# A four-image attention block on one core: the first image loaded in halves of columns and normalised in three pieces

## The chip, the cores and the metric

The kernel runs on one core of one Trainium2 chip. The metric is the time of the program on the device in microseconds; the figure to compare is the median of several runs.

## What is computed

The input `x` is four images of 256 channels and 32 x 32 pixels. It is first normalised over 32 groups of 8 channels (mean and variance over the 8 channels and all pixels). The first 128 channels then go through attention with four heads, a projection and a batch normalisation over images and pixels; the other 128 pass; the result is added to `x`.

```python
g = _gn(x)                                   # 32 groups of 8 channels
x_attn, x_skip = g[:, :128].reshape(B, 128, N), g[:, 128:]
qkv = einsum('oc,bcn->bon', w_qkv, x_attn)   # q, k, v: 4 heads of 32
attn = softmax(einsum('bhdn,bhdm->bhnm', q, k) * 32 ** -0.5)
out = einsum('bhnm,bhdm->bhdn', attn, v)
out = einsum('oc,bcn->bon', w_proj, out)
out = (out - mean) * rsqrt(var + 1e-5) * gamma + beta   # over images and pixels
return x + concatenate([out, x_skip], axis=1)
```

## The kernel before, in words

The channels lie on the 128 partitions, the 1024 pixels of an image along the columns, all in fp32. Each engine's instructions are written by hand in one block for each engine, with semaphores between them; an engine works through its block in order. SP and ACT also issue the transfers, each on its own queue.

The start is a chain for the first image. SP (lines 296 to 298) and ACT (394 to 396) each load two quarters of the image's columns, 128 partitions x 256 columns, on semaphores `x_first[0..3]`. SP then loads the Q, K and V weights (299), ACT the projection's weights, gamma and beta (397 to 399). SP waits for `x_first[1]`, its own second quarter (301), before it issues the seven loads of the other images and of the other channels (302 to 305).

DVE takes channel statistics of the four quarters in the order 0, 2, 1, 3, as they come from the two queues (`first_stats`, 816 to 822), and aggregates them (838). PE forms the means over each group of 8 channels by products with a constant matrix (`group_means`, 573 and 574): first the means, then, with what DVE makes of them (853), the variances. DVE adds the epsilon (867), POOL takes the root (368), DVE refines it in a Newton step (829 to 831) and normalises the image into `xn` in two pieces of 512 columns (882, called at 946 and 947).

PE fills its waits with products that nobody reads (`keep_busy`, 558): `WARM` = 10 of them ahead of the first mean product, 2 between the mean products, and 6 behind the four turns of the weights (694). An fp32 product shows as two passes in the trace, so ten products are 20 instructions. ACT copies the turned weights out (401).

Then PE makes the first image's Q and K in six pieces listed in `FIRST` (223 to 228; `make_first`, 599): K of columns 0 to 127, Q of 0 to 255, Q of 256 to 511, K of 128 to 511, and the second half of each. Four of them come before the first score product (652). Each waits for as many pieces of `xn` as it reads (597). DVE and ACT copy them out of the accumulators (901, 465). V (612) follows a step later.

From there the loop over 4 images x 2 halves of queries x 8 chunks of keys runs in steps: PE makes the scores of a step (652), ACT the exponentials (457), PE the weighted sum (668), DVE adds the exponentials up (920), and between steps PE takes in the Q, K, V of the next image, the projection, and sums. At the end come the batch normalisation, the residual and the stores. The other images' channel statistics (`channel_stats`, 808 to 814) and normalisations (`normalise`, 877) stand between DVE's additions; `make_qk` and `make_v` wait for `xn_ready` with a count that starts at the number of pieces of the first image (585, 607).

Of the kernel before, what the change touches and what calls it, by code (L numbers as in the profile page):

```python
# [11 lines left out]
P = 128  # L12
# [4 lines left out]
BANK = 512  # L17
# [2 lines left out]
V_FIRST = (12, 13)  # L20
V_LATER = (10, 11)
PIECES = 2
WARM = 10
WARM_MEANS = (2, 6)
QUARTER = 256
LEAST, MOST = 1e-15, 1e15
DMA = 16
RING = 8
# [5 lines left out]
def conv_attention(nc: bass.Bass, x, w_qkv, w_proj, gamma, beta, out):  # L34
    B, C, H, W = x.shape
    N = H * W
# [3 lines left out]
    NH = N // BANK  # L40
# [6 lines left out]
    x_d = x.rearrange("b (t c) h w -> b t c (h w)", t=T)  # L47
    out_d = out.rearrange("b (t c) h w -> b t c (h w)", t=T)

    with ExitStack() as ctx:  # L50
        def sb(name, shape, dt=F32):
            return ctx.enter_context(nc.sbuf_tensor(name, shape, dt))
# [4 lines left out]
        def sem(name):  # L57
            return ctx.enter_context(nc.semaphore(name))

        x_sb = sb("x_sb", [P, T, B, N])  # L60
# [7 lines left out]
        half = sb("half", [P, T * B])  # L68
        gb = sb("gb", [P, 2])
        stats = sb("stats", [P, T * B, NH, 6])  # L70
        stats_first = sb("stats_first", [P, N // QUARTER, 6])
        mv = sb("mv", [P, T * B, 2])
        means = sb("means", [P, 2, 2, 2 * T * B])
        g_mean = sb("g_mean", [P, T * B])
# [41 lines left out]
        ps_full = banks[:, 6]  # L116

        x_in = [[sem(f"x_in{t}{b}") for b in range(B)] for t in range(T)]
        x_first = [sem(f"x_first{q}") for q in range(N // QUARTER)]
        w_in = sem("w_in")  # L120
        gb_in = sem("gb_in")
        const_made = sem("const_made")
# [9 lines left out]
        xn_ready = sem("xn_ready")  # L132
# [56 lines left out]
        def wait(eng, semaphore, value):  # L189

            if value > 0:
                eng.wait_ge(semaphore, value)
# [17 lines left out]
        def needs_maxima(eng):  # L210
# [9 lines left out]
        PIECE = ((0, 0), (1, 0), (1, 1), (0, 1))  # L220


        FIRST = ((1, slice(0, P), 0),
                 (0, slice(0, BANK // 2), 1),
                 (0, slice(BANK // 2, BANK), 2),
# [27 lines left out]
        for b in range(B):  # L253
            f = b * NH
# [36 lines left out]
        LAST_COLS = [slice(i * BANK // PIECES, (i + 1) * BANK // PIECES) for i in range(PIECES)]  # L291
        LAST_SUMS = [home("last", 0, i)[:, 0:BANK // PIECES] for i in range(PIECES)]

        @block.sync
        def _(sp):
            for q in range(2):
                cols = slice(q * QUARTER, (q + 1) * QUARTER)
                sp.dma_start(x_sb[:, 0, 0, cols], x_d[0, 0][:, cols]).then_inc(x_first[q], DMA)
            sp.dma_start(w_rows[:, 0:3, :], w_qkv.rearrange("(j o) c -> o j c", j=3)).then_inc(w_in, DMA)

            sp.wait_ge(x_first[1], DMA)
            for t in range(T):
                for b in range(B):
                    if t or b:
                        sp.dma_start(x_sb[:, t, b], x_d[b, t]).then_inc(x_in[t][b], DMA)

            def turn_sums(f):

                wait(sp, sums_taken, f + 1)
                sp.dma_start(sums_c[:, f % NH], sums[0:P:D]).then_inc(sums_in, DMA)  # L310

            def store_reciprocals(f):

                wait(sp, rec_done, f + 1)
                wait(sp, rec_in, f * DMA)
                sp.dma_start(rec_d.rearrange("h (i e) -> (h i) e", e=SC), rec_c[:, f % NH]).then_inc(rec_out, DMA)

            def spread_reciprocals(f):

                wait(sp, rec_out, (f + 1) * DMA)  # L320
                wait(sp, o_ready, f)
                sp.dma_start(rec[:], rec_d.unsqueeze(1).to_broadcast([HEADS, D, BANK])).then_inc(rec_in, DMA)

            for f in range(B * NH - 1):
                turn_sums(f)
                store_reciprocals(f)
                spread_reciprocals(f)
                if f >= 4:


                    wait(sp, rec_in, (f + 1) * DMA)
                    for b in ((f - 4,) if f < B * NH - 2 else (B - 2, B - 1)):
                        wait(sp, skip_done, b + 1)
                        sp.dma_start(out_d[b, 1], x_sb[:, 1, b]).then_inc(out_sent, DMA)
            turn_sums(B * NH - 1)
            for f in range(B * NH):
                b, n = divmod(f, NH)

                sp.wait_ge(res_ready, f + 1)
                sp.dma_start(out_d[b, 0][:, n * BANK:(n + 1) * BANK], y_sb[:, f, :]).then_inc(out_sent, DMA)  # L340
            sp.wait_ge(out_sent, (B + B * NH) * DMA)
# [49 lines left out]

        @block.scalar
        def _(act):
            for q in range(2, 4):
                cols = slice(q * QUARTER, (q + 1) * QUARTER)
                act.dma_start(x_sb[:, 0, 0, cols], x_d[0, 0][:, cols]).then_inc(x_first[q], DMA)
            act.dma_start(w_rows[:, 3, :], w_proj).then_inc(w_in, DMA)
            act.dma_start(gb[:, 0:1], gamma.rearrange("(c o) -> c o", o=1)).then_inc(gb_in, DMA)
            act.dma_start(gb[:, 1:2], beta.rearrange("(c o) -> c o", o=1)).then_inc(gb_in, DMA)
# [70 lines left out]
            for b in range(B):  # L470
                f = b * NH
# [48 lines left out]
            with act.If(needs_maxima(act)):  # L520
                with act.Fori(0, B) as b:
# [3 lines left out]
                    with act.Fori(0, MC) as c:  # L525
                        i = b * MC + c
# [19 lines left out]
        def _(pe):  # L546
# [33 lines left out]
            def make_qk(b, i):  # L580

                j, n = PIECE[i]
                dst = home("qk", b, i)
                bank_free("qk", b, i)
                wait(pe, xn_ready, b + 2)
                for strip in STRIPS:
                    made = nc.tensor.matmul(dst[strip], w_T[:, j, strip], xn[:, n * BANK:(n + 1) * BANK], start=True,  # L587
                                            stop=True)
                made.then_inc(qk_done, 1)

            def make_first(i):

                j, cols, at = FIRST[i]
                dst = home("first", 0, 5) if at is None else banks[:, at]
                if at is None:
                    bank_free("first", 0, 5)
                wait(pe, xn_ready, 2 if cols.start >= BANK else 1)
                for strip in STRIPS:
                    made = nc.tensor.matmul(dst[strip, 0:cols.stop - cols.start], w_T[:, j, strip], xn[:, cols],  # L599
                                            start=True, stop=True)  # L600
                made.then_inc(qk_done, 1)

            def make_v(b, n):

                dst = home("v", b, n)
                bank_free("v", b, n)
                wait(pe, xn_ready, b + 2)
                for i in range(MC // NH):
                    m = n * MC // NH + i
                    for c, strip in enumerate(STRIPS):  # L610
                        keys = slice(m * P + c * D, m * P + (c + 1) * D)
                        made = nc.tensor.matmul(dst[strip, i * P:(i + 1) * P], xn[:, keys], w_T[:, 2, :],  # L612
                                                start=True, stop=True)
                made.then_inc(v_done, 1)
# [88 lines left out]
            for s in range(B * STEPS):  # L703
# [7 lines left out]
                what, b, i = extra[s][:3] if s in extra else (None, 0, 0)  # L711
# [17 lines left out]
            for s in steps:  # L729
                wait(pe, exp_done, exps[s + 1])  # L730
                for i in range(PIECES):
                    made = last_part(probs[:, s % RING], LAST_COLS[i], LAST_SUMS[i], s == steps[0], s == steps[-1])
# [11 lines left out]
            for i, cols in enumerate(LAST_COLS):  # L744
                wait(pe, o_ready, last_f + i + 1)
                for strip in STRIPS:
                    made = nc.tensor.matmul(home("y", B - 1, 1)[strip, cols], w_T[:, 3, strip], o_last[:, cols],
                                            start=True, stop=True)
# [7 lines left out]
            with pe.If(needs_maxima(pe)):  # L756
                with pe.Fori(0, B) as b:
                    pe.wait_ge(full_xn, b + 1)
                    for j in range(2):
# [3 lines left out]
                        for n in range(NH):  # L763
                            cols = slice(n * BANK, (n + 1) * BANK)
# [34 lines left out]
        def _(dve):  # L799
            links = [0]  # L800

            def link(ins):

                links[0] += 1
                ins.then_inc(dve_done, 1)
                dve.wait_ge(dve_done, links[0])

            def channel_stats(i):

                t, b = divmod(i, B)  # L810
                dve.wait_ge(x_in[t][b], DMA)
                for n in range(NH):
                    made = nc.vector.bn_stats(stats[:, i, n, :], x_sb[:, t, b, n * BANK:(n + 1) * BANK])  # L813
                return made

            def first_stats():


                for q in (0, 2, 1, 3):
                    dve.wait_ge(x_first[q], DMA)  # L820
                    made = nc.vector.bn_stats(stats_first[:, q, :], x_sb[:, 0, 0, q * QUARTER:(q + 1) * QUARTER])
                return made

            def newton(r, var, root, tmp, width):
# [8 lines left out]
            def group_statistics(i):  # L833

                cols = NORMED[i]
                for c in range(cols.start, cols.stop):
                    src = stats[:, c] if c else stats_first[:]
                    made = nc.vector.bn_aggr(mv[:, c, :], src.rearrange("p n s -> p (n s)"))
                made.then_inc(stats_ready, 1)

            def group_deviations(i):
# [35 lines left out]
            def normalise(b, cols=slice(0, N)):  # L877

                wait(dve, v_done, b * NH)
                if b:  # L880
                    wait(dve, qk_done, len(FIRST) + (b - 1) * 4)
                nc.vector.tensor_scalar(xn[:, cols], x_sb[:, 0, b, cols], g_mean[:, b:b + 1], rstd[:, b:b + 1],
                                        ALU.subtract, ALU.mult).then_inc(xn_ready, 1)
# [54 lines left out]
                wait(dve, y_ready, f + 1)  # L938
                return nc.vector.bn_stats(y_stats[:, f, :], y_sb[:, f, :])  # L939

            link(first_stats())
            group_statistics(0)
            group_deviations(0)
            group_variances(0)
            group_roots(0)
            for n in range(NH):
                normalise(0, slice(n * BANK, (n + 1) * BANK))
            take_first(1)
            take_first(3)
            channel_stats(1)  # L950
# [137 lines left out]
```

## Time and profile before

| what | value |
|---|---|
| median of 3 runs | 196.03 us (195.88 to 197.74) |
| profiled execution | 196.21 us |
| its span, first to last instruction | 194.5 us |
| busy, share of the span | PE 92%, DVE 86%, ACT 80%, POOL 5% |
| chain that ended last | PE 62%, DVE 18%, DMA 8%, issue 6%, ACT 3% |

The span is the profiled execution from the first instruction to the last; 1.7 us of its time lie around it. PE is TensorE's products and PEld its weight loads, which overlap with them; DVE, ACT, POOL and SP are VectorE, ScalarE, GpSimd and SyncE; SPq and ACTq are their queues, where transfers are issued. A busy PE is not a PE at its peak, since its products are pipelined and their ends are modelled: two passes that follow each other overlap in the list. The chain is followed back from the last instruction, at each step to what released it. Times in a timeline count from the start of the span.

### The profile page before, as it was taken

How to read it: one execution, taken by the hardware profiler on the slowest of the kernel's cores; microseconds unless marked ns; L12 is line 12 of the kernel's file. 1: busy time of each engine (PE TensorE's matmuls, PEld its weight loads, DVE VectorE, ACT ScalarE, POOL GpSimd, SP SyncE). 2: the span in 40 equal slices, each digit the busy share in tenths (PEclk: the TensorE clock that was granted, in tenths of full speed). 3: DMA queues.
4: the chain of work that ended last, by engine and by line, in shares of the span. 5: the costliest groups of instructions: out<-in, count | busy, mean ns of one | idle time of the engine just before them, and what ended most of it. 6: DMA issues, size and time to landing. Idle time of an engine off the chain costs nothing.

```text
span 194.5 us, 5104 instructions
## 1 busy us (share of the span) xinstructions
PE 178.1 (92%) x2172; PEld 51.6 (27%) x2172; DVE 167.2 (86%) x172; ACT 155.6 (80%) x211; POOL 9.0 (5%) x21
## 2 busy tenths in 40 slices
PE   7999999999999999999999999999899989999200
PEld 7824322223322221242222221241121212132100
DVE  2569999879999999597998986999998979986774
ACT  2158889989899898988898988989988997992383
POOL 4100050000000000000000002000000000000400
PEclk9999999999999999999999999999999999999855
DMA  5891000000100010000100010001300022015037
GB/s 161 302 408 53 0 0 3 0 5 13 50 0 5 0 30 29 0 5 5 54 3 2 3 56 0 6 4 37 127 3 2 7 85 80 2 48 225 3 136 301
DMA packets 7155, 10.95 MB, mean 56 GB/s; under 512 B 2780, under 2 KB 3804, under 8 KB 7132
## 3 DMA queue, kind: packets, MB, share of 16 engines
q1 hardware_dynamic: 6412, 10.28, 14.5%
q10 hardware_dynamic: 720, 0.33, 0.6%
q8 instruction: 18, 0.29, 0.6%
q14 instruction: 5, 0.04, 0.1%
HBM read 6.29 MB, written 4.25 MB: 54 GB/s over the span
## 4 chain that ended last, share of the span: by engine, by line
PE 62%; DVE 18%; DMA 8%; issue 6%; ACT 3%; POOL 1%; ACTq 0%; DVEq 0%; POOLq 0%
PE banks L652 24%; PE banks L668 20%; DVE acc L920 9%; PE banks L587 5%; DMA rec<-rec_d 5%; DVE y_sb L1065 3%; PE banks L558 3%; DMA rec_d<-rec_c 2%; PE banks L612 2%; PE banks L679 2%; PE banks L599 2%; PE banks L622 2%; ACT probs L457 2%; DVE x_sb L894 1%; DVE y_stats L939 1%
## 5 line engine op out<-in xcount | busy, mean ns | idle before, releaser
L457 ACT ACTIVATE probs<-banks 128x1024 f32<-128x1024 f32 (+2 forms) x148 | 125.4, 908 | 18.7 <-PE banks L652 16.7
L920 DVE TENSOR_TENSOR acc<-acc,probs 128x2048 f32<-128x2048 f32 x46 | 105.1, 2284 | 6.3 <-ACT probs L457 5.8
L652 PE MATMUL banks<-qk 32*64 32x512 f32 x1024 | 71.3, 612 | 0.0
L668 PE MATMUL banks<-probs,v_T 128*32 128x512 f32 x512 | 67.8, 604 | 0.0
L652 PEld LDWEIGHTS banks<-qk 32*64 32x64 f32 x1024 | 15.0, 129 | 45.2 <-ACT probs L457 34.9
L668 PEld LDWEIGHTS banks<-probs,v_T 128*32 128x32 f32 x512 | 10.4, 108 | 50.9 <-ACT probs L457 28.4
L920 DVE TENSOR_TENSOR acc<-probs 128x2048 f32<-128x2048 f32 x8 | 18.3, 2282 | 4.2 <-ACT probs L457 4.2
L587 PE MATMUL banks<-xn,w_T 128*32 128x512 f32 x96 | 12.5, 592 | 0.0
L368 POOL TENSOR_TENSOR r<-g_var,half 128x1 f32<-128x1 f32 (+2 forms) x3 | 4.5, 1486 | 113.1 <-DVE g_var L867 113.1
L813 DVE BATCH_NORM_STATS2 stats<-x_sb 128x6 f32<-128x512 f32 x14 | 9.0, 682 | 0.0
L622 PE MATMUL banks<-o_n,w_T 128*32 128x512 f32 x56 | 7.3, 595 | 1.5 <-DVE o_n L934 1.5
L612 PEld LDWEIGHTS banks<-w_T,xn 128*32 128x32 f32 x256 | 7.2, 110 | 5.1 <-issue 4.2
L612 PE MATMUL banks<-w_T,xn 128*32 128x128 f32 x256 | 8.5, 273 | 0.1
L934 DVE TENSOR_TENSOR o_n<-o_raw,rec 128x512 f32<-128x512 f32 x7 | 4.8, 686 | 3.5 <-DMA rec<-rec_d 3.4
L558 PE MATMUL banks<-busy 128*128 128x128 f32 x36 | 6.8, 363 | 1.0 <-POOL busy L345 1.0
L679 PE MATMUL banks<-acc,ones 128*32 128x512 f32 x56 | 7.3, 592 | 0.0
L408 ACT COPY qk<-banks 128x512 f32<-128x512 f32 x12 | 7.2, 597 | 0.0
L1065 DVE TENSOR_TENSOR y_sb<-y_sb,x_sb 128x512 f32<-128x512 f32 x8 | 5.5, 692 | 1.5 <-ACT y_sb L542 1.4
L542 ACT ACTIVATE y_sb<-y_sb,bn 128x512 f32<-128x512 f32 x8 | 5.7, 799 | 1.3 <-DVE bn L1032 1.3
L558 PEld LDWEIGHTS banks<-busy 128*128 128x128 f32 x36 | 6.3, 269 | 1.0 <-POOL busy L345 1.0
L442 ACT COPY y_sb<-banks 128x512 f32<-128x512 f32 x7 | 4.2, 606 | 1.3 <-PE banks L622 1.3
L587 PEld LDWEIGHTS banks<-xn,w_T 128*32 128x32 f32 x96 | 3.1, 110 | 7.2 <-issue 6.9
(83 smaller groups left out, 77.6 us busy)
## 6 DMA issues: line engine op xcount, KB each, us to landing
x_sb<-in_x SPq DMA_DIRECT2D x7, 512.0 KB, 7.3
out<-x_sb SPq DMA_DIRECT2D x4, 512.0 KB, 2.7
out<-y_sb SPq DMA_DIRECT2D x8, 256.0 KB, 2.1
rec<-rec_d SPq DMA_DIRECT2D x7, 256.0 KB
x_sb<-in_x ACTq DMA_DIRECT2D x2, 128.0 KB, 3.2
x_sb<-in_x SPq DMA_DIRECT2D x2, 128.0 KB, 3.0
w_rows<-in_L_conv_w_qkv SPq DMA_DIRECT2D x1, 192.0 KB, 3.2
sums_c<-sums SPq DMA_DIRECT2D x8, 8.0 KB
```

The costliest lines, as they stand in the source:

```text
L408: nc.scalar.copy(qk[:, b % 2, j, n * BANK:(n + 1) * BANK], home("qk", b, i)).then_inc(qk_by_act, 1)
L457: nc.scalar.activation(probs[:, s % RING, h:h + len(at)], banks[:, at[0]:at[-1] + 1], ACT.Exp, scale=SCALE).then_inc(exp_done, 1)
L558: nc.tensor.matmul(banks[:, 0, 0:P], busy[:], busy[:], start=True, stop=True)
L587: made = nc.tensor.matmul(dst[strip], w_T[:, j, strip], xn[:, n * BANK:(n + 1) * BANK], start=True, stop=True)
L612: made = nc.tensor.matmul(dst[strip, i * P:(i + 1) * P], xn[:, keys], w_T[:, 2, :], start=True, stop=True)
L622: made = nc.tensor.matmul(dst[strip], w_T[:, 3, strip], o_n[:], start=True, stop=True)
L652: made = nc.tensor.matmul(banks[wide, into[h]], qk[rows, b % 2, 1, keys], qk[rows, b % 2, 0, n * BANK:(n + 1) * BANK], start=True, stop=True)
L668: made = nc.tensor.matmul(ps_o[rows], v_T[:, b % 2, m, rows], probs[:, s % RING, h], start=(m == 0), stop=(m == MC - 1))
L679: made = nc.tensor.matmul(dst[h * D:(h + 1) * D], ones[:], acc[:, n, h], start=True, stop=True)
L813: made = nc.vector.bn_stats(stats[:, i, n, :], x_sb[:, t, b, n * BANK:(n + 1) * BANK])
L920: nc.vector.tensor_tensor(acc[:, n], old, probs[:, s % RING], ALU.add).then_inc(add_done, 1)
L1065: nc.vector.tensor_tensor(y_sb[:, f, :], y_sb[:, f, :], x_sb[:, 0, b, n * BANK:(n + 1) * BANK], ALU.add)\
```

## The change

The first image is loaded by a function that SP and ACT share: each loads its own 64 partitions, in two transfers of 512 columns, and both count on the same semaphore of a half, so that a half is there at 2 x 16. The statistics of the first image are taken by `channel_stats` like those of the others, in two instructions of 512 columns that wait for a half each, and aggregated over 2 x 6 numbers in place of 4 x 6. SP issues the seven other loads when the first half is there from both queues. The first image is normalised in pieces of 256, 256 and 512 columns, and the counts that wait for `xn_ready` follow. Ahead of the first mean product stand 8 unread products in place of 10.

```diff
-WARM = 10
+WARM = 8
...
-        x_first = [sem(f"x_first{q}") for q in range(N // QUARTER)]
+        x_first = [sem(f"x_first{n}") for n in range(NH)]
...
+        FIRST_COLS = (slice(0, BANK // 2), slice(BANK // 2, BANK), slice(BANK, N))
...
+        def first_image(eng, rows):
+            for n in range(NH):
+                cols = slice(n * BANK, (n + 1) * BANK)
+                eng.dma_start(x_sb[rows, 0, 0, cols], x_d[0, 0][rows, cols]).then_inc(x_first[n], DMA)
...
-            for q in range(2):
-                cols = slice(q * QUARTER, (q + 1) * QUARTER)
-                sp.dma_start(x_sb[:, 0, 0, cols], x_d[0, 0][:, cols]).then_inc(x_first[q], DMA)
+            first_image(sp, slice(0, P // 2))
...
-            sp.wait_ge(x_first[1], DMA)
+            sp.wait_ge(x_first[0], 2 * DMA)
...
-            for q in range(2, 4):
-                cols = slice(q * QUARTER, (q + 1) * QUARTER)
-                act.dma_start(x_sb[:, 0, 0, cols], x_d[0, 0][:, cols]).then_inc(x_first[q], DMA)
+            first_image(act, slice(P // 2, P))
...
-                wait(pe, xn_ready, 2 if cols.start >= BANK else 1)
+                wait(pe, xn_ready, 1 + sum(cols.stop > piece.stop for piece in FIRST_COLS))
...
             def channel_stats(i):
                 t, b = divmod(i, B)
-                dve.wait_ge(x_in[t][b], DMA)
+                if i:
+                    dve.wait_ge(x_in[t][b], DMA)
                 for n in range(NH):
+                    if not i:
+                        dve.wait_ge(x_first[n], 2 * DMA)
                     made = nc.vector.bn_stats(stats[:, i, n, :], x_sb[:, t, b, n * BANK:(n + 1) * BANK])
...
-            for n in range(NH):
-                normalise(0, slice(n * BANK, (n + 1) * BANK))
+            for cols in FIRST_COLS:
+                normalise(0, cols)
```

On DVE, at the start of its program before (`stats_first` holds the quarters' statistics, `mv` mean and variance of each channel, `nt` the Newton step's parts):

```order
L821 BN_STATS stats_first<-x_sb 128x6 [waits x_first0]
L821 BN_STATS stats_first<-x_sb 128x6 [waits x_first2]
L821 BN_STATS stats_first<-x_sb 128x6 [waits x_first1]
L821 BN_STATS stats_first<-x_sb 128x6 [waits x_first3]
L838 BN_AGGR mv<-stats_first 128x2 [waits dve_done]
...
L882 TENSOR_SCALAR xn<-x_sb,g_mean,rstd 128x512 [waits dve_done]
L882 TENSOR_SCALAR xn<-x_sb,g_mean,rstd 128x512
L901 COPY qk<-banks 128x256 [waits qk_done]
```

And on DVE at the same place after:

```order
L819 BN_STATS stats<-x_sb 128x6 [waits x_first0]
L819 BN_STATS stats<-x_sb 128x6 [waits x_first1]
L835 BN_AGGR mv<-stats 128x2 [waits dve_done]
...
L879 TENSOR_SCALAR xn<-x_sb,g_mean,rstd 128x256 [waits dve_done]
L879 TENSOR_SCALAR xn<-x_sb,g_mean,rstd 128x256
L879 TENSOR_SCALAR xn<-x_sb,g_mean,rstd 128x512
L898 COPY qk<-banks 128x256 [waits qk_done]
```

Four statistics of a quarter each, on four semaphores, are now two of a half each, on two; the normalisation is one instruction longer.

On PE, at the start of its program before (`busy` is the matrix of the unread products):

```order
L558 MATMUL banks<-busy 128x128 [waits busy_made]
L558 MATMUL banks<-busy 128x128 x9
L573 MATMUL banks<-mv,centre 128x1 [waits stats_ready,const_made]
L574 MATMUL banks<-mv,group_avg 128x1
L558 MATMUL banks<-busy 128x128 x2
L574 MATMUL banks<-spread,group_avg 128x1 [waits stats_ready]
```

And on PE at the same place after:

```order
L561 MATMUL banks<-busy 128x128 [waits busy_made]
L561 MATMUL banks<-busy 128x128 x7
L576 MATMUL banks<-mv,centre 128x1 [waits stats_ready,const_made]
L577 MATMUL banks<-mv,group_avg 128x1
L561 MATMUL banks<-busy 128x128 x2
L577 MATMUL banks<-spread,group_avg 128x1 [waits stats_ready]
```

The order is the same; two products fewer stand ahead of the first wait for the statistics.

## Rows read from the trace of the kernel before

**Rows 1.** Busy time, share of the span and instructions of each engine.
```profile
PE 178.1 (92%) x2172; PEld 51.6 (27%) x2172; DVE 167.2 (86%) x172; ACT 155.6 (80%) x211; POOL 9.0 (5%) x21
```
**Rows 2.** Chain that ended last, 0 to 30 us: start us, us, what.
```profile
1.04 4.63 PE banks L558 x20
...
5.80 0.50 PE banks L573 x2
...
8.72 0.56 DVE xn L882
```
**Rows 3.** Timeline, 0 to 30 us: start, us, engine, line, instruction, idle time before it.
```profile
4.59 3.23 SPq L305 DMA_DIRECT2D x_sb<-in_x  x7
4.60 0.75 DVE L821 BATCH_NORM_STATS2 stats_first<-x_sb 128x6 f32<-128x256 f32 x2 [0.42 <-DMA x_sb<-in_x]
5.39 0.26 DVE L838 BATCH_NORM_AGGREGATE mv<-stats_first 128x2 f32<-128x24 f32 x1
...
6.16 0.36 PE L574 MATMUL banks<-mv,group_avg 128*128 128x1 f32 x2
...
6.38 0.69 PE L558 MATMUL banks<-busy 128*128 128x128 f32 x4
...
6.91 0.37 PE L574 MATMUL banks<-spread,group_avg 128*128 128x1 f32 x2
...
7.14 0.63 PE L694 MATMUL banks<-ident,w_rows 128*128 128x128 f32 x4
...
7.61 1.50 PE L558 MATMUL banks<-busy 128*128 128x128 f32 x12
...
9.41 1.94 PE L599 MATMUL banks<-xn,w_T 128*32 128x128 f32 x32 [0.29 <-DVE xn L882]
...
10.32 0.42 DVE L901 COPY qk<-banks 128x256 f32<-128x256 f32 x1 [0.61 <-PE banks L599]
...
11.27 1.12 PE L652 MATMUL banks<-qk 32*64 32x512 f32 x16
...
11.88 1.28 DVE L813 BATCH_NORM_STATS2 stats<-x_sb 128x6 f32<-128x512 f32 x2
```
**Rows 4.** Lines 298, 396, 397: issue ns min/median/max, first and last start; us to landing.
```profile
L298 SPq DMA_DIRECT2D x_sb<-in_x x2: 388/398/408, 0.8 to 1.2; - x2
...
DMA to landing us min/median/max: 2.6/3.0/3.3
...
L396 ACTq DMA_DIRECT2D x_sb<-in_x x2: 407/430/454, 0.8 to 1.2; - x2
...
DMA to landing us min/median/max: 2.8/3.2/3.6
...
L397 ACTq DMA_DIRECT2D w_rows<-in_L_conv_w_proj x1: 453/453/453, 1.7 to 1.7; - x1
...
DMA to landing us min/median/max: 3.9/3.9/3.9
```
**Rows 5.** Stretches of 0.5 us: PE busy, granted clock, DMA share, GB/s.
```profile
2.50:3.00 0.50, 0.50 (x4) 1.00 0.91 303
...
7.50:8.00 0.50, 0.50 (x7) 1.00 0.99 401
```
**Rows 6.** DVE by line and form: busy us, mean ns of one | idle before.
```profile
L813 DVE BATCH_NORM_STATS2 stats<-x_sb 128x6 f32<-128x512 f32 x14 | 9.0, 682 | 0.0
...
L882 DVE TENSOR_SCALAR xn<-x_sb,g_mean,rstd 128x1024 f32<-128x1024 f32 x3 | 2.4, 794 | 0.0
...
L882 DVE TENSOR_SCALAR xn<-x_sb,g_mean,rstd 128x512 f32<-128x512 f32 x2 | 1.0, 544 | 0.0
L838 DVE BATCH_NORM_AGGREGATE mv<-stats 128x2 f32<-128x12 f32 x7 | 0.8, 171 | 0.1
...
L838 DVE BATCH_NORM_AGGREGATE mv<-stats_first 128x2 f32<-128x24 f32 x1 | 0.3, 262 | 0.0
```
**Rows 7.** Stretches: busy us of PE, PEld, DVE, ACT, POOL; clock, DMA share, GB/s.
```profile
1.04:4.83 3.79, 3.79 (x17) 3.79 (x18) 0.98 (x3) 1.28 (x1) 1.85 (x7) 1.00 0.71 206
4.83:5.70 0.87, 0.85 (x4) 0.55 (x3) 0.79 (x3) 0.00 (x0) 0.00 (x0) 1.00 0.13 22
```

More of the change, by code:

```diff
@@ L22 @@
 PIECES = 2
-WARM = 10
+WARM = 8
 WARM_MEANS = (2, 6)
-QUARTER = 256
 LEAST, MOST = 1e-15, 1e15
@@ L70, in conv_attention @@
         stats = sb("stats", [P, T * B, NH, 6])
-        stats_first = sb("stats_first", [P, N // QUARTER, 6])
         mv = sb("mv", [P, T * B, 2])
@@ L584, in make_qk @@
                 bank_free("qk", b, i)
-                wait(pe, xn_ready, b + 2)
+                wait(pe, xn_ready, b + len(FIRST_COLS))
                 for strip in STRIPS:
@@ L606, in make_v @@
                 bank_free("v", b, n)
-                wait(pe, xn_ready, b + 2)
+                wait(pe, xn_ready, b + len(FIRST_COLS))
                 for i in range(MC // NH):
@@ L810, in channel_stats @@
                 t, b = divmod(i, B)
-                dve.wait_ge(x_in[t][b], DMA)
+                if i:
+                    dve.wait_ge(x_in[t][b], DMA)
                 for n in range(NH):
+                    if not i:
+                        dve.wait_ge(x_first[n], 2 * DMA)
                     made = nc.vector.bn_stats(stats[:, i, n, :], x_sb[:, t, b, n * BANK:(n + 1) * BANK])
[L814 to L821, printed above, removed]
                 return made
@@ L836, in group_statistics @@
                 for c in range(cols.start, cols.stop):
-                    src = stats[:, c] if c else stats_first[:]
-                    made = nc.vector.bn_aggr(mv[:, c, :], src.rearrange("p n s -> p (n s)"))
+                    made = nc.vector.bn_aggr(mv[:, c, :], stats[:, c].rearrange("p n s -> p (n s)"))
                 made.then_inc(stats_ready, 1)
@@ L939, in y_statistics @@
                 return nc.vector.bn_stats(y_stats[:, f, :], y_sb[:, f, :])
-            link(first_stats())
+            link(channel_stats(0))
             group_statistics(0)
```

## The prediction

> **What bounds the kernel now.** I read the page's table of busy time first, then the chain that ended last, then the start of the program as a timeline, and last the landing times of the loads. The table shows no free engine: PE 92%, DVE 86%, ACT 80% of 194.5 us [rows 1]. The change touches nothing in the middle. All that it edits lies before the first score product (line 652), at 11.27 us [rows 3]. So the question is whether these 11 us are serial, and whether time won there reaches the end. The chain answers the first: from 1.04 us it goes through the unread products (line 558), the mean products (573, 574), small steps of DVE and POOL and the first normalisation (882) [rows 2] to the Q/K products (599) and the scores [rows 3]. The start of what follows is set by what came before; the loads of the other images don't set it, for DVE turns to the next image at 11.88 without an idle moment ahead of it [rows 3]. So a microsecond won ahead of line 599 should be a microsecond at the end, and little is there to be won.
>
> **The transfers.** 512 KB of the first image move before as after; the pieces of a row are 1 KB now and 2 KB after. Before, SP's second transfer is issued at 1.2 us and lands 3.3 us later, at 4.5 to 4.6; ACT's at 1.2 + 3.6 = 4.8 [rows 4]. DVE starts its second pair of statistics at 4.60, on SP's quarter, and ACT's later landing is hidden behind the first of the two [rows 3]. After, one instruction needs both parts of a half, so it starts at 4.8 less x, where x is what the larger pieces bring. No row has 2 KB pieces. Bounds: in 1 KB pieces the core gets 303 GB/s, with the 4 KB rows of the later loads 401 [rows 5]; 512 KB take 1.73 us at the first and 1.31 at the second, so x is at most 0.42. Below: the two queues' second landings stand 0.3 apart, and if the half comes by that much later again, x is -0.3. I take 0.11: 2 KB is nearer to the row of 1 KB.
>
> **The statistics.** Before, the second pair runs 4.60 to 5.35 (0.75 us for two of 256 columns), and the aggregation over 24 numbers takes 0.262 and ends at 5.65 [rows 3, 6]. After: start 4.80 - 0.11 + 0.02 = 4.71, one of 512 columns 0.682, an aggregation over 12 numbers 0.171 [rows 6], with the same 0.04 between: end 5.60. That is 0.05 us earlier; with the ends of x it lies between 0.36 earlier and 0.36 later.
>
> **The unread products.** Each is two passes of PE; the first ten fill 1.04 to 5.67 [rows 2], so PE came free as late as the statistics (5.65). Eight end at about 4.83. Taken alone the removal is worth nothing, since the mean products wait for DVE; it only keeps PE from holding back statistics that come before 5.67. What it adds is a hole: PE is idle from 4.83 to about 5.7, where before it was busy for 0.85 of 0.87 us [rows 7]. I cost the hole at nothing in the likeliest case; what it costs if that is wrong is the first rival.
>
> **The normalisation.** PE's first Q/K products need 256 columns in place of 512. The row for 512 is 0.544 us, that for 1024 is 0.794 [rows 6], so 512 columns more cost 0.25 and the fixed part is 0.29; 256 columns come to 0.42 by that line. Bounds: 0.27 if it halves, 0.54 if it does not shrink. I take 0.42, the line of the two rows: the first product starts 0.12 us earlier. The two pieces of now end 1.00 after the first starts, one piece 0.544, so they follow each other by 0.46 [rows 6]; for 256 columns that is 0.33 by the same slope. So piece two is ready 0.75 after the first starts, piece three at 0.33 + 0.33 + 0.54 = 1.2, about 9.9 us. The 32 passes of line 599 take 1.94 us [rows 3] and only the latter part of them needs piece two, so it is in time; DVE's next copy waits for PE to about 10.15 (10.32 now [rows 3]), so the third instruction is hidden there. The twelve unread passes end at 9.11 [rows 3], 0.05 less after, and piece one reaches PE at 9.2: PE is not in the way.
>
> **SP's wait.** The seven big loads waited for SP's second quarter (issue at 4.59 [rows 3]). They now wait for the first half from both queues, 0.8 + 2.8 = 3.6 us [rows 4]. Behind that wait stand only these loads and then the turned sums of much later. The loads are not waited for, as shown, so earlier brings nothing. On SP's queue they stand behind the first image; on ACT's they may press on w_proj, which landed at 1.7 + 3.9 = 5.6 [rows 4] and is needed for the turned weights at 7.14 [rows 3]. That is 1.5 us of cover, and the price without it is in the second rival.
>
> **The sum.** 0.05 (statistics) + 0.12 (normalisation) = 0.17 us, all on the path. The profiled execution took 196.21 us, its span 194.5 and 1.7 around it; it becomes 196.04. It stood 0.18 above the median of the runs shown, 196.03, so the median becomes 195.86; I say 195.9. A measurement here can tell about 1%, 2 us: this is no change.
>
> **Rivals.**
>
> *The hole delays PE's faster clock (slower).* Up to 5.67 us twenty unread passes take 4.63 us (0.23 each), after 7.61 twelve take 1.50 (0.125) [rows 3]. So PE begins at the lower of its two levels, 1.2 GHz, and reaches 2.4 at about 6 us, amid the mean products: the first two of these take 0.50 us, the next two 0.36 [rows 2, 3]. (The granted clock reads 1.00 in the first stretch too [rows 7]; the passes have to tell.) Ahead of that rise stood 4.6 us without a hole. If the hole makes the rise late, the work grows by the rates above: the first pair of group averages 0.36 to 0.50, four unread passes 0.69 to 0.93, the second pair 0.37 to 0.50, together 0.5 us; the turned weights 0.63 to 0.93 and the twelve passes 1.50 to 2.78, together 1.6 [rows 3]. Less the 0.3 us that PE idles ahead of line 599 now, that line starts 1.8 us later: 197.8. With a rise halfway through the twelve it is about half, 196.9. The point from which it decides is 7.6 us: a rise before that costs at most 0.5. Were the level low through the Q/K products too (1.94 us), 199 is reached. For it: the hole falls just ahead of the present rise. Against it: the products return after 0.9 us, and the idle 0.29 us ahead of line 599 leaves the level alone.
> The Trainium skill, "TensorE: Matmul & The Clock Gate", section "Part 1: The HAM clock gate", says that the throttled state is the default and that activity releases it; by that rule less activity ahead of the rise speaks against this change. The trace agrees in that the rise follows sustained products; no run so far shows it with a hole.
>
> *Nothing is won.* Waiting for the slower of two queues eats the normalisation's gain, or the early loads press on w_proj. With x at -0.3 the statistics come 0.36 later, against 0.12 won: 196.3. If w_proj came 2 us later, at 7.6, the turned weights and the twelve passes (0.63 and 1.50, overlapping by 0.16) would end at 9.6 and line 599 start 0.2 later: 196.2. The cover of 1.5 us speaks against the second.
>
> *The larger pieces do more.* With x at 0.42 the statistics come 0.36 earlier, and with the normalisation halved 0.27 more: 195.4. Against it: the mean products would then run wholly at the lower level, and the unread passes would be in the way.
>
> **Chances.** My case 0.47, the late clock 0.27 (0.18 of it within 1%, 0.09 above), nothing won 0.16, more won 0.10. Faster by over 1% would need 2 us out of 11, for which nothing speaks: 0.02, out of the last case. Slower by over 1%: 0.09. Within: 0.89. The range must take in most of the late clock: 195.3 to 197.5; my case alone 195.6 to 196.2.
>
> **What would show it.** DVE: two statistics of 512 columns, the second at about 4.7, the aggregation ended at 5.6; three pieces of xn from 8.67; the first Q/K product at about 9.25 (9.41 now); the first score at 11.1 (11.27 now). PE: the eight unread products end at 4.83, the mean products start at 5.7 and their second pair already takes 0.36, the twelve passes 1.50. It is wrong if the twelve take over 2 us (late clock), if the second statistics start after 4.9, or if the shift at the first score is not there at the end.

## The result, and the profile after

The changed kernel takes 198.56 us (median of 6 executions, 198.0 to 200.07), the kernel before 196.18 in the same series; the ratio is 1.0106 (95% interval 1.006 to 1.0152). It is slower by about 1%, and outside the range of 195.3 to 197.5. The ratios here and below leave out executions over 1.5% above the fastest of their kernel, five of 212 to 441 us among them (one of e1, one of e10, three of the kernel before) for which the record shows no cause; the medians are of all executions.

The profiled execution took 200.07 us, the slowest of the six. Its timeline, in the columns of [rows 3]:

```profile
0.79 1.21 SPq L299 DMA_DIRECT2D x_sb<-in_x  x2
...
1.05 3.78 PE L561 MATMUL banks<-busy 128*128 128x128 f32 x16 [1.05 <-POOL busy L350]
...
4.13 0.69 DVE L819 BATCH_NORM_STATS2 stats<-x_sb 128x6 f32<-128x512 f32 x1 [4.13 <-DMA x_sb<-in_x]
5.83 0.69 DVE L819 BATCH_NORM_STATS2 stats<-x_sb 128x6 f32<-128x512 f32 x1 [1.01 <-DMA x_sb<-in_x]
6.56 0.21 DVE L835 BATCH_NORM_AGGREGATE mv<-stats 128x2 f32<-128x12 f32 x1
...
6.92 0.56 PE L576 MATMUL banks<-mv,centre 128*128 128x1 f32 x2 [2.09 <-DVE mv L835]
...
7.34 0.56 PE L577 MATMUL banks<-mv,group_avg 128*128 128x1 f32 x2
...
7.76 1.20 PE L561 MATMUL banks<-busy 128*128 128x128 f32 x4
...
9.04 1.09 PE L697 MATMUL banks<-ident,w_rows 128*128 128x128 f32 x4
...
9.93 2.73 PE L561 MATMUL banks<-busy 128*128 128x128 f32 x12
...
10.61 1.19 DVE L879 TENSOR_SCALAR xn<-x_sb,g_mean,rstd 128x256 f32<-128x256 f32 x3
...
12.59 1.93 PE L602 MATMUL banks<-xn,w_T 128*32 128x128 f32 x32
```

Read it against [rows 3] from the top. The second statistics start at 5.83 (4.60 before, 4.71 forecast), so the aggregation ends at 6.77, 1.12 us later than before. PE is done with its unread products at 4.83 and idle for 2.09 us, not 0.9. The mean products then take 0.56 us for two (0.50 and 0.36 before), four unread passes 1.20 (0.69), the turned weights 1.09 (0.63) and the twelve passes 2.73 (1.50): PE is at its lower level up to 12.5 us, where before it had risen at 6.1 (the passes tell it; the granted clock reads 1.00 in this stretch too). The first Q/K product starts at 12.59 against 9.41. That is 3.18 us, and it splits along the chain: 1.12 up to the end of the aggregation; 0.77 from there to the start of `xn` (3.84 us against 3.07); 1.29 from `xn` to the first product (1.98 against 0.69), all of it behind the twelve passes.

The first of DVE's additions is late by 3.18 us too, and so is every one up to 151 us, within 0.02, but for two at 97 and 100 us (2.98). Then 0.4 us come on top, behind one small transfer, and 0.2 more near the end, ahead of ACT's first step on line 545. SP's queue after, and the same place before:

```profile
154.55 0.32 SPq L321 DMA_DIRECT2D rec_d<-rec_c  x1
157.98 0.53 SPq L327 DMA_DIRECT2D rec<-rec_d  x1
```

```profile
151.35 0.32 SPq L316 DMA_DIRECT2D rec_d<-rec_c  x1
154.35 0.54 SPq L322 DMA_DIRECT2D rec<-rec_d  x1
```

The second row waits for the landing of the first: 3.4 us against 3.0, where the other transfers of this line take 1.4, but for one at about 90 us (2.4 and 3.1). What lengthens it is shown at the end.

The issue and landing of the first image's transfers, which answer to [rows 4], and DVE's forms, which answer to [rows 6]:

```profile
L299 SPq DMA_DIRECT2D x_sb<-in_x x2: 573/574/575, 0.8 to 1.4; - x2
L299 ACTq DMA_DIRECT2D x_sb<-in_x x2: 580/721/862, 0.8 to 1.4; - x2
...
DMA to landing us min/median/max: 2.8/3.3/4.4
```

```profile
L879 DVE TENSOR_SCALAR xn<-x_sb,g_mean,rstd 128x256 f32<-128x256 f32 x2 | 0.7, 412 | 0.0
...
L835 DVE BATCH_NORM_AGGREGATE mv<-stats 128x2 f32<-128x12 f32 x1 | 0.2, 209 | 0.0
```

To issue a transfer of 64 partitions takes 0.57 to 0.86 us against 0.39 to 0.45 for one of 128, and the last lands 4.4 us after its issue against 3.6. By the packets of the trace it is ACT's part that is late: the pieces of SP's queue end at 3.85 us and those of ACT's at 5.04, against 4.13 and 4.31 before. The piece of 256 columns takes 0.412 us, as worked out from the other two lengths.

### The profile page after: what moved, and what is told of

It reads as the page before. It is cut to its first block, busy times and chain, and to the rows that moved or that the text cites. A ratio compares the mean times of both kernels' runs of the same rounds, so it can differ in the third digit from the quotient of the medians.

```text
span 198.2 us, 5095 instructions
## 1 busy us (share of the span) xinstructions
PE 179.9 (91%) x2168; PEld 53.0 (27%) x2168; DVE 167.1 (84%) x171; ACT 155.8 (79%) x211; POOL 9.0 (5%) x21
## 4 chain that ended last, share of the span: by engine, by line
PE 61%; DVE 17%; DMA 11%; issue 6%; ACT 3%; POOL 1%; ACTq 0%; SPq 0%; DVEq 0%; POOLq 0%
PE banks L655 23%; PE banks L671 20%; DVE acc L917 9%; PE banks L590 5%; DMA rec<-rec_d 5%; DVE y_sb L1062 3%; DMA rec_d<-rec_c 2%; DMA x_sb<-in_x 2%; PE banks L615 2%; PE banks L682 2%; PE banks L602 2%; PE banks L625 2%; ACT probs L460 2%; PE banks L561 2%; DVE x_sb L891 1%
## 5 line engine op out<-in xcount | busy, mean ns | idle before, releaser
L819 DVE BATCH_NORM_STATS2 stats<-x_sb 128x6 f32<-128x512 f32 x16 | 10.3, 685 | 5.1 <-DMA x_sb<-in_x 5.1
L590 PE MATMUL banks<-xn,w_T 128*32 128x512 f32 x96 | 12.5, 592 | 0.0
L561 PE MATMUL banks<-busy 128*128 128x128 f32 x32 | 7.7, 429 | 1.0 <-POOL busy L350 1.0
L561 PEld LDWEIGHTS banks<-busy 128*128 128x128 f32 x32 | 7.1, 332 | 1.0 <-POOL busy L350 1.0
```

The costliest lines, as they stand in the source:

```text
L561: nc.tensor.matmul(banks[:, 0, 0:P], busy[:], busy[:], start=True, stop=True)
```

## The experiments

Theory A: a hole in PE's work ahead of the mean products, a time in which PE has nothing to do, delays the rise of its clock, and the late transfers make the hole larger. The rivals: the late transfers alone did it; or something else did. One table for all runs; it has the profiled execution's end of the first aggregation, start of the first Q/K product, time of the twelve passes (e9 has eighteen there), and the time from the issue of `rec_d<-rec_c` at about 151 us to that of the transfer that waits for its landing. The kernel before ran beside each series, at medians of 195.62 to 195.85.

| run | median, us | ratio (interval) | stats end | Q/K | twelve | landing |
|---|---|---|---|---|---|---|
| before | | | 5.65 | 9.41 | 1.50 | 3.0 |
| after | 198.56 | 1.0106 (1.006 to 1.0152) | 6.77 | 12.59 | 2.73 | 3.4 |
| e1 before, 8 products | 197.73 | 1.0024 (0.9981 to 1.0066) | 5.62 | 11.48 | 2.77 | 2.9 |
| e2 after, 13 | 195.17 | 0.9954 (0.992 to 0.9988) | 6.54 | 10.01 | 1.50 | 1.4 |
| e3 transfers alone, 10 | 197.78 | 1.0083 (1.0043 to 1.0123) | 6.26 | 10.77 | 2.76 | 3.2 |
| e4 three pieces alone, 10 | 195.51 | 0.9974 (0.9942 to 1.0006) | 5.39 | 8.87 | 1.50 | 3.3 |
| e5 e2, loads later | 195.24 | 0.9973 (0.9957 to 0.999) | 6.16 | 10.05 | 1.50 | 1.6 |
| e6 e2, halves of 128 | 194.99 | 0.9955 (0.9934 to 0.9977) | 5.63 | 9.11 | 1.50 | 1.4 |
| e7 quarters, pieces, 13 | 194.99 | 0.9959 (0.9938 to 0.998) | 5.44 | 9.34 | 1.50 | 1.4 |
| e8 before, 13 | 194.79 | 0.9957 (0.9936 to 0.9978) | 5.40 | 9.31 | 1.50 | 1.4 |
| e9 before, 3 more later | 195.11 | 0.997 (0.9938 to 1.0003) | 5.56 | 9.48 | - | 1.4 |
| e10 before, 6 | 197.89 | 1.0054 (1.0013 to 1.0095) | 5.61 | 10.84 | 2.14 | 3.3 |
| e11 e6, 12 | 195.56 | 0.9982 (0.9954 to 1.0011) | 5.70 | 9.17 | 1.50 | 3.4 |
| e12 e7, 12 | 195.63 | 0.998 (0.9958 to 1.0003) | 5.51 | 9.23 | 1.50 | 3.5 |
| e13 after, 10 | 197.13 | 1.0051 (1.0016 to 1.0086) | 6.59 | 10.06 | 1.50 | 3.2 |
| e14 after, quarters back | 197.16 | 1.0018 (0.9979 to 1.0058) | 5.59 | 10.69 | 2.00 | 2.8 |

**e1, the smaller hole alone.** The kernel before with

```diff
-WARM = 10
+WARM = 8
```

> The kernel before with 8 unread products ahead of the mean products in place of 10, and nothing else. The transfers stay, so the statistics end at 5.65 us and PE idles from 4.83 to 5.7. Theory A (a hole of 0.9 us is enough to delay the rise of PE's clock): the twelve unread passes take 2 to 2.8 us in place of 1.50, the first Q/K product starts at 10.3 to 11.2 us in place of 9.41, the time is 197.0 to 198.0. Rival B (the late transfers alone did it, a short hole is harmless): first Q/K product at 9.4, twelve passes 1.5 us, 196.2.

In the profiled execution the first Q/K product came at 11.48, later still than theory A has it, but the ratio is the same as before within its interval: eleven of the twelve executions run from 195.38 to 199.18, and one took 300.51. By itself it settles nothing.

**e2, no hole.** The changed kernel with

```diff
-WARM = 8
+WARM = 13
```

> The changed kernel with 13 unread products in place of 8: the 26 passes last until about 7.0 us, so PE has no hole ahead of the mean products, while the transfers and the three pieces of the normalisation stay. Theory A (hole delays the clock): the rise comes at about 6 us as before, the twelve passes take 1.5 us, the first Q/K product comes at 10.4 us (1.1 late for the transfers, 0.1 early for the normalisation, 12.59 in the changed kernel), 197.1 to 197.4. Rival B (the clock's rise is late for another reason than the hole): first Q/K product after 12 us, 198.5 to 200.

```profile
1.05 4.96 PE L561 MATMUL banks<-busy 128*128 128x128 f32 x26 [1.05 <-POOL busy L350]
6.68 0.35 PE L576 MATMUL banks<-mv,centre 128*128 128x1 f32 x2 [0.68 <-DVE mv L835]
...
8.35 1.50 PE L561 MATMUL banks<-busy 128*128 128x128 f32 x12
10.01 1.93 PE L602 MATMUL banks<-xn,w_T 128*32 128x128 f32 x32 [0.16 <-DVE xn L879]
```

Five more unread products, and the clock rises amid them, at 4.8 us (26 passes in 4.96 us); PE then still idles for 0.68 us, but the mean products take 0.35 and the twelve passes 1.50; the first Q/K product is 2.58 us earlier than in the changed kernel, with the statistics almost as late (6.54). All twelve executions lie between 194.87 and 195.62. Theory A stands and B is out; but the time is lower than A said, below the kernel before, although the first Q/K product is 0.6 later than there.

**e3, the transfers alone.** The changed kernel with 10 products and two pieces:

```diff
-WARM = 8
+WARM = 10
...
-        FIRST_COLS = (slice(0, BANK // 2), slice(BANK // 2, BANK), slice(BANK, N))
+        FIRST_COLS = (slice(0, BANK), slice(BANK, N))
```

> The changed kernel's transfers, statistics of halves and SP's wait, with 10 unread products and the normalisation in two pieces of 512 as before. The statistics should end at 6.7 us (5.65 before) in every theory, if the transfers are what made them late. Theory A: the hole is 5.68 to 6.9, 1.2 us; if that is enough to delay the clock the time is 198.0 to 199.5, with the first Q/K product at 12 us or later. Rival B (only a hole of some 2 us delays it): 197.3, first Q/K product at 10.5.

Stretches of its profile (busy us of PE, PEld, DVE, ACT, POOL; granted clock, DMA share, GB/s):

```profile
5.26:6.41 1.15, 0.00 (x1) 0.03 (x1) 0.90 (x2) 0.00 (x0) 0.00 (x0) 1.00 0.71 54
6.41:8.07 1.66, 1.66 (x14) 1.65 (x15) 0.50 (x3) 0.00 (x0) 0.05 (x1) 1.00 0.95 370
8.07:11.49 3.42, 3.42 (x26) 3.07 (x28) 1.50 (x5) 0.58 (x1) 0.50 (x1) 0.50 1.02 419
11.49:13.00 1.51, 1.51 (x28) 0.53 (x20) 0.42 (x1) 0.64 (x2) 0.00 (x0) 1.00 1.03 420
```

Here the level is seen to fall behind a hole: PE had its higher level by 4.7 us, idled from 5.26 to 6.41, and from 8.07 to 11.49 the granted clock reads 0.50, while PE is busy throughout. So a level that was already there can also drop, after PE's work had resumed; that the hole did it is argued from this one profile. The statistics ended at 6.26, between the 5.65 of before and the 6.7 expected, and the time of 197.78 and the first Q/K product at 10.77 lie between what A said (198.0, 12) and what B said (197.3, 10.5): the profile speaks for A here, the time for neither.

**e4, three pieces alone.** The kernel before with

```diff
-            for n in range(NH):
-                normalise(0, slice(n * BANK, (n + 1) * BANK))
+            for cols in FIRST_COLS:
+                normalise(0, cols)
```

> The kernel before with the first image normalised in 256 + 256 + 512 columns, its transfers and 10 unread products kept. By the durations of 512 and 1024 columns the first Q/K product starts 0.12 us earlier (9.29 in place of 9.41): 196.0 to 196.1. Rival: the extra instruction holds up DVE's next copies and nothing is won: 196.2 to 196.4.

(`FIRST_COLS` and the counts that wait for `xn_ready` are those of the changed kernel.) 195.51, ratio 0.9974 with an interval up to 1.0006: a gain of the expected size is not excluded, and not shown by the time. In the profile the piece does what was worked out: from the start of `xn` to the first Q/K product it takes 0.56 us (8.31 to 8.87), 0.69 before.

**e5, the big loads later.** e2 with

```diff
-            sp.wait_ge(x_first[0], 2 * DMA)
+            sp.wait_ge(x_first[1], 2 * DMA)
```

> The changed kernel with 13 unread products (no hole), and SP holds the seven big loads back until the second half of the first image is there. With the loads early (the run before this one of 13 unread products) the two statistics started at 4.06 and 5.60 us. Theory P (the transfers of 64 partitions are slower by themselves): the starts stay at 4.0 to 4.2 and 5.3 to 5.8, the time within 0.3 us of 195.2. Rival L (the big loads, now early, hold up the second half): the second starts at 4.7 to 4.9, the first Q/K product 0.8 earlier, 194.4.

The first statistics start at 4.08, the second at 5.22 (5.32 to 5.83 in the four profiles with early loads), the time is e2's. If the early loads cost the second half anything, it is 0.1 to 0.6 us; the rest of the lateness is the transfers' own.

**e6, halves of 128 partitions.** e2 with

```diff
-            first_image(sp, slice(0, P // 2))
+            first_image(sp, 0)
...
-            first_image(act, slice(P // 2, P))
+            first_image(act, 1)
```

where `first_image(eng, n)` issues one transfer of the half `n` of the columns in all partitions, and each half is waited for with one transfer's count.

> The changed kernel with 13 unread products; each half of the columns is one transfer of 128 partitions in pieces of 2 KB, the first half on SP's queue, the second on ACT's. Theory P1 (64 partitions make the transfers slow, not the pieces of 2 KB): issue about 0.4 us as for 128 partitions before, both halves landed by 4.5 to 4.9, the second statistics start at 4.9 to 5.5 behind the first. Rival P2 (pieces of 2 KB make them slow): issue 0.57 us or more, the last landing at 5.4 or later, as with 64 partitions.

```profile
L298 ACTq DMA_DIRECT2D x_sb<-in_x x1: 407/407/407, 0.8 to 0.8; - x1
L298 SPq DMA_DIRECT2D x_sb<-in_x x1: 388/388/388, 0.8 to 0.8; - x1
...
DMA to landing us min/median/max: 3.3/3.4/3.5
```

The same 2 KB pieces in 128 partitions are issued in 0.39 to 0.41 us and all there at 4.3, ahead of the quarters' 4.8. The pieces aren't slow; P1 holds. (There is also one transfer a queue in place of two, but the quarters have two a queue and are no later than 4.8.) The aggregation ends at 5.63.

**e7 and e8, quarters with 13 products**, with three pieces and with two (e8 is the kernel before with `WARM = 13`).

> The quarters of 128 partitions of the kernel before, with the normalisation in three pieces and 13 unread products: against the changed kernel with 13 only the transfers (and the statistics that go with them) differ. Theory: its statistics end at 5.4 to 5.7 in place of 6.54, the first Q/K product comes at 9.0 to 9.3 in place of 10.01, the runs lie within 1 us of each other, 194.3 to 194.8. Rival (the transfers' lateness costs nothing at the end, for something later waits anyway): 195.0 to 195.3.

> The kernel before with 13 unread products and nothing else. Theory A: without a hole the level rises in every run, the runs above 197 us that the kernel before has now and then are gone, 194.7 to 195.5, and the same kernel with three pieces is faster by the 0.1 to 0.3 us of the shorter first piece. Rival: the three more products hold up the mean products by up to 0.8 us and the time is that of before or more, 195.7 to 196.5.

Against e2, e7 gets to the first Q/K product 0.67 us earlier, and 0.2 of it shows in the medians (194.99 against 195.17): the time is the rival's and not the theory's. Up to 172 us e7's profile is ahead by 0.68, then by 0.12: the last `rec<-rec_d` lands 5.2 us after its issue in e7 and 4.7 in e2, and DVE waits for it in both. Why is not shown. e8 has the lowest median, 194.79, below both kernels of the change; three pieces show no gain over two here, and in e7's profile PE's passes ended later and held the mean products back to 6.09 (5.92 in e8). Every execution of e8 lies between 194.41 and 195.45: those above 197 are gone. But its first Q/K product is only 0.10 earlier than before, and its end, profile against profile, 1.6 us (0.8 in the medians). In its profile 1.24 of this come between 151 and 160 us, and the same 1.24 in e2, e5, e6 and e7: all with 13 products, whatever the transfers.

**e9, three products elsewhere.** In that stretch `rec_d<-rec_c` lands after 1.4 us with 13 products and after 3.0 before. The kernel before with

```diff
-WARM_MEANS = (2, 6)
+WARM_MEANS = (2, 9)
```

> The kernel before with 9 unread products in place of 6 ahead of the Q/K products, and 10 ahead of the mean products as before. All kernels with 13 unread products came 1.24 us earlier out of the stretch from 151 to 160 us, where the transfer rec_d<-rec_c took 1.4 us in place of 3.0. Theory F (three more products anywhere at the start move PE's instructions, and with them a fetch of instructions that collides with this transfer): the transfer takes 1.4 to 1.5 us, DVE's wait of 1.2 us for rec is gone, the first Q/K product is 0.05 to 0.2 late, 194.4 to 195.0 where the clock rises early. Rival R (only products ahead of the mean products do it, by the clock): the transfer keeps its 3 us, 195.6 to 195.9.

SP's queue and DVE in e9, then in e12:

```profile
151.44 0.32 SPq L316 DMA_DIRECT2D rec_d<-rec_c  x1
152.88 0.54 SPq L322 DMA_DIRECT2D rec<-rec_d  x1
```

```profile
158.12 0.68 DVE L934 TENSOR_TENSOR o_n<-o_raw,rec 128x512 f32<-128x512 f32 x1
```

```profile
151.17 0.32 SPq L318 DMA_DIRECT2D rec_d<-rec_c  x1
154.68 0.54 SPq L324 DMA_DIRECT2D rec<-rec_d  x1
```

```profile
159.37 0.69 DVE L936 TENSOR_TENSOR o_n<-o_raw,rec 128x512 f32<-128x512 f32 x1 [1.43 <-DMA rec<-rec_d]
```

Theory F holds in the profile, though the interval of e9's ratio reaches 1.0003: three more products at another place bring the landing back to 1.4 us, and DVE's step on `rec` has no wait, where one product fewer (e12) leaves it 1.43 us of waiting. Two executions of e9 at 196.8 and 197.2 remain, as A would have it, for ahead of the mean products stand 10; no profile of them shows it.

**e10, a larger hole.** The kernel before with `WARM = 6`.

> The kernel before with 6 unread products in place of 10 ahead of the mean products: PE idles from about 3.97 to 5.77 us, 1.8 us, with the transfers of before. Theory A (a hole ahead of the mean products delays the rise of PE's clock): the twelve unread passes take 2.5 to 2.8 us, the first Q/K product comes at 10.5 to 11.5 us, the median is 197.0 to 199.0 and hardly a run is below 196. Rival B (the hole is harmless, the late transfers are what counts): 9.4 us and 195.7; 194.5 if the fetch of instructions misses the transfer at 151 us.

```profile
1.05 2.93 PE L558 MATMUL banks<-busy 128*128 128x128 f32 x12 [1.05 <-POOL busy L345]
5.76 0.56 PE L573 MATMUL banks<-mv,centre 128*128 128x1 f32 x2 [1.78 <-DVE mv L838]
...
8.77 2.14 PE L558 MATMUL banks<-busy 128*128 128x128 f32 x12
10.84 1.61 PE L599 MATMUL banks<-xn,w_T 128*32 128x128 f32 x28
```

With the old transfers and a hole of 1.78 us the level rises amid the twelve passes, and the first Q/K product is 1.43 us late. The twelve took 2.14 where 2.5 to 2.8 was expected; the time came out as said. Eleven of twelve executions are above 197, one of them at 440.17. A hole of this size alone is enough.

**e11 and e12, 12 products**, in e6 and in e7.

> Halves of the columns as one transfer of 128 partitions on each queue, three pieces, 12 unread products in place of 13. If PE's last unread product held back the mean products by 0.1 us at 13, the first Q/K product comes 0 to 0.1 earlier than 9.11; the fetch of instructions moves by one product, so the stretch from 151 to 160 us should stay short. 194.5 to 195.0.

> Quarters of 128 partitions as before, three pieces, 12 unread products in place of 13. The mean products started at 6.09 with 13, behind the unread ones, while the statistics were ready at 5.44; with 12 they start 0.1 to 0.4 earlier. 194.4 to 194.9, the best of the quarters' kernels; the rival is a hole that comes back when the clock rises early, with single runs above 197.

Both expectations missed. The first Q/K product came at 9.17 and 9.23, but the landing is back at 3.4 and 3.5 us, and with it the time, 195.6: a single product at the start of PE's program moves the end by about 0.6 us in the medians, of which 0.2 may be the series (195.85 and 195.62 for the kernel before beside them), and by 1.1 in the profiles.

**e13 and e14, one part put back at a time**: the changed kernel with `WARM = 10`, and with the quarters, their statistics and SP's wait of before.

> The changed kernel with the two unread products put back (10), and nothing else. The transfers alone make the statistics late (end at 6.3 to 6.8 us), so PE idles from 5.3 or 5.7 to 6.4 or 6.9. Theory A (any hole of about 1 us ahead of the mean products delays the clock or drops it again): most of the loss stays, 197.3 to 198.3. Rival T (the removed products are the cause): about 196.2, with the late transfers' 0.6 us and no late clock.

> The changed kernel with the quarters of 128 partitions, their statistics and SP's wait put back: 8 unread products and the three pieces stay. The hole is 4.83 to 5.5 or 5.8, 0.7 to 0.9 us. Theory A: the clock is late in about half of the executions, median 196 to 198, spread from 195.2 to 199. Rival U (only the hole of 1.2 to 2.1 us that the late transfers make is harmful): 195.5, none above 197.5.

Each gives back 0.9 of the 2.4 us: 197.13 and 197.16, the kernel before beside them 195.66. Their executions spread from 195.5 to 199.6 and to 198.9, and e13's profile, of 196.22, is one where the level had risen in time: twelve passes in 1.50. The interval of e14's ratio includes 1, so its loss rests on the median. Neither part alone is the cause: either one opens a hole, the two together one of 2.1 us.

The length of the hole is not all that counts. From e6, e5 and e13, in this order:

```profile
1.05 4.63 PE L560 MATMUL banks<-busy 128*128 128x128 f32 x26 [1.05 <-POOL busy L349]
```

```profile
1.05 5.91 PE L561 MATMUL banks<-busy 128*128 128x128 f32 x26 [1.05 <-POOL busy L350]
```

```profile
1.05 4.59 PE L561 MATMUL banks<-busy 128*128 128x128 f32 x20 [1.05 <-POOL busy L350]
6.73 0.35 PE L576 MATMUL banks<-mv,centre 128*128 128x1 f32 x2 [1.10 <-DVE mv L835]
...
8.40 1.50 PE L561 MATMUL banks<-busy 128*128 128x128 f32 x12
```

The same 26 passes, begun at the same time and unbroken, take 4.63 or 5.91 us: by their spacing (0.21 us at the lower level, 0.11 at the higher) the rise comes at 4.1 us in e6 and at 6.8 in e5, and in between in the other profiles with 10 or more products, but for e9's 4.0. Where it came before PE went idle, the idle time cost nothing in e2 (0.68 us), e9 (0.76) and e13 (1.10), and the level dropped later in e3 (1.15). In the four profiles with fewer products, e1, e10, e14 and the changed kernel, PE went idle at 4.0 or 4.8 us before any rise, and the rise came at 9.8 to 12.6. So eight products end inside the span of time in which the level rises, and what that costs differs from one execution to the next; thirteen last until it has risen in all five profiles that have them ahead of the mean products. What moves the rise, and why e3 lost its level where e13 kept it, is open.

## Why the prediction was wrong, point by point

*What bounds it.* Right up to 151 us: the shift at the first Q/K product reached DVE's first addition in full and stayed (two additions near 100 us apart). Behind that it is not so: from there to the end the shift changed by +0.6 us in the changed kernel and by -1.7 in e2 and e6, with the landings of `rec_d<-rec_c` and `rec<-rec_d`, so that a microsecond ahead of line 599 is not always one at the end.

*The transfers.* Wrong, and the first step that failed. x was put between -0.3 and 0.42; it was -1.0 (second statistics at 5.83 against 4.8 + 0.02), and -0.4 to -0.8 in e5, e3, e2 and e13, which have the same transfers. The bounds came from transfers of 128 partitions, cut by the size of their pieces; what changed the landing was the 64 partitions, of which no row of before told. e6 separates the two. How a transfer of 64 partitions loses its time beyond the longer issue is open: the changed kernel's trace puts it on ACT's queue, in e2 the pieces of both queues end late (4.8 and 4.9 us), and no run tells why.

*The unread products.* Wrong, and the step that cost most. The hole was costed at nothing in the likeliest case and taken as 0.9 us; with the late statistics it was 2.1. The two choices were made apart, though the end of the hole is the end of the statistics. The first rival named the mechanism, the place and the rate of the loss; it had 1.8 us for a level that rises behind the twelve passes, and the profile shows 2.06: 0.77 ahead of `xn`, where 0.5 stood (the four unread passes took 1.20 and not 0.93), and 1.29 behind it, as it had it. For a rise halfway through the twelve its own rates give 1.15 us and not 0.9; e14's and e10's profiles show 1.28 and 1.43. It was given 0.27. e10 makes it the rule for a hole of 1.8 us; with one of 0.9 (e1, e14) seven or eight of twelve executions are above 196.9, so there the outcome is in part chance; with the 2.1 us that the late transfers made of it, all six executions of the changed kernel are at 198.0 or above. The Trainium skill, "TensorE: Matmul & The Clock Gate", "Part 1: The HAM clock gate", names the throttled state as the default that activity releases; the rule spoke against the change, and the runs agree: the rise came at 10.1 us behind six products (e10) and at 5.0 amid thirteen (e8).

*The normalisation.* Right: 0.412 us for 256 columns (0.42 forecast), and 0.13 us less from `xn` to the first product in e2 and e4 (0.12 forecast). In the changed kernel it was worth nothing, since PE was not there.

*SP's wait.* Right that nothing at the end hangs on it (e5).

*The sum.* 0.17 us earlier at the first Q/K product was forecast, 3.18 later was measured in the profiled execution: 1.12 from the transfers, 2.06 from the clock. The remaining 0.4, behind `rec_d<-rec_c`, and 0.2 near the end stood in no case. That execution was the slowest of its kernel; the medians lie 2.4 us apart.

## What to carry to other kernels

Work that only keeps TensorE busy ahead of a wait has to last until the clock has risen, at the latest that the profiles show, and until that wait ends or shortly before; a change to what ends the wait is a change to the hole, and the two are costed together. A transfer cut by partitions is not priced by rows of transfers of all partitions: hold such a bound open. When a kernel's executions spread, look first at when the clock rose in a profile of each.

## What the runs showed of the hardware

A product more or less at the start of PE's program moved a wait 150 us later. The page of the profile lists a queue named instruction (q8, 18 packets of 16 KB in both kernels); that it brings the engines their programs is taken from its name. Where such a packet started 0.35 to 1.47 us after the issue of `rec_d<-rec_c`, the landing took 2.4 to 3.5 us, and 1.4 elsewhere (1.6 once, in e5); five that started at 1.36 to 1.41 left it at 1.4, while one at 1.40, in the changed kernel, gave the 3.4. At about 90 us every kernel has such a meeting, at no lasting cost: the shift of DVE's additions is the same on both sides of it. In the profile of before the packet started 0.75 us after the issue and took 1.1, and the last of the transfer's 128 pieces of 64 bytes left at 1.97 us, 1.01 to 1.02 in its transfers that met none. With 13 products, and in e9, the packet came 0.75 to 1.28 us before the issue.

The Trainium skill, "DMA: Bandwidth & Descriptors", "Queues, rings and completion order", says that each DMA engine takes turns between queues and drains a whole packet of one before it switches. The trace agrees: 120 of the pieces leave by 1.01 us, and the last eight, a sixteenth as for one of 16 DMA engines, leave as the packet ends, at 1.87 to 1.97 us in before (the packet ends at 1.88) and at 2.30 to 2.39 in the changed kernel (2.32).
